# First chunk of a DLRM interaction tower: a bank for each shift, matmuls of unread result, and an earlier row load

## The diff under test

The shift of each of the 7 units of chunk 0 gets a bank of its own; the first four are issued before any sum, and the others after the sums of units 0 to 2. Matmuls whose result nobody reads are added: 5 instead of 4 behind the first shifts, 2 after each of the sums of units 3 to 5, and 4 after the last. x1_lo of chunk 0 is written in two parts, the first 128 columns alone, and the first tile of layer 1 waits for that part only. SP loads x0 of chunk 1 before it stores the rows by d, no longer after it.

```diff
--- before.py
+++ after.py
@@ -99,7 +99,9 @@
...
-BUSY_TURNED, BUSY_FIRST = 4, 4
+BUSY_TURNED, BUSY_FIRST, BUSY_SUM, BUSY_LAST = 4, 5, 2, 4
+
+SHIFTS_AHEAD = 4
...
@@ -282,6 +284,8 @@
         z_cross_in = sem("z_cross_in")
...
         x1_hi_set = sem("x1_hi_set")
+
+        x1_head = sem("x1_head")
         x1_done = sem("x1_done")
...
         bank_done = sem("bank_done")
@@ -311,6 +315,8 @@
...
         spare_banks = (ps_t[5], ps_y)
+
+        shift_banks = (ps_t[5], ps_y, ps_t[0], ps_t[1], ps_t[2], ps_t[3], ps_t[4])
         top2_banks = ((ps_t[4], ps_t[5]), (ps_x1, ps_t[0]))
...
@@ -529,8 +535,8 @@
...
             next_ids(1)
+            load_x0(0, 1)
             store_by_d(0)
-            load_x0(0, 1)
             load_x0_t(0, 0)
...
             for c in range(1, CHUNKS):
@@ -877,8 +883,15 @@
                 cols = slice(c * CHUNK, (c + 1) * CHUNK)
...
+                    lo = 0
+                    if once(chunk) and chunk == 0:
+                        lo = P
+                        dve.wait_ge(x1_hi_set, 1)
+                        dve.scalar_tensor_tensor(x1_lo[:, 0:P], ps_x1[:, 0:P], b0_sb[:, 0:1],
+                                                 x1_hi[:, 0:P].bitcast(F32), ALU.add, ALU.subtract).then_inc(x1_head, 1)
+                        cols = slice(P, CHUNK)
                     dve.wait_ge(x1_hi_set, chunk + 1)
-                    dve.scalar_tensor_tensor(x1_lo[:, cols], ps_x1[:, :], b0_sb[:, 0:1], x1_hi[:, cols].bitcast(F32),
+                    dve.scalar_tensor_tensor(x1_lo[:, cols], ps_x1[:, lo:], b0_sb[:, 0:1], x1_hi[:, cols].bitcast(F32),
                                              ALU.add, ALU.subtract).then_inc(x1_done, 1)
...
                                       ps_x1[:, :].rearrange("p (b d) -> p b d", d=D), AX.X,
@@ -969,7 +982,7 @@
                 if t >= Z_RING:
...
                 dve.wait_ge(selected, m + 1)
-                dve.tensor_tensor(z[:, t % Z_RING, :], spare_banks[m % 2][0:PAIRS, :], x0_copies[:, 0, :],
+                dve.tensor_tensor(z[:, t % Z_RING, :], shift_banks[m][0:PAIRS, :], x0_copies[:, 0, :],
                                   ALU.mult).then_inc(z_set, 1)
...
             def first_low_parts(m):
@@ -1117,7 +1130,9 @@
             def block_of(k, first, prepares):
...
                     s, q = divmod(p, BANKS)
-                    if q == 0 and s % TPC == 0:
+                    if first and p == 0:
+                        pe.wait_ge(x1_head, 1)
+                    elif q == 0 and (s % TPC == 0 or first and s == 1):
                         pe.wait_ge(x1_done, 2 * (CHUNKS * k + s // TPC) + 1)
...
                     w = FIELDS_OF[q] * H
@@ -1147,18 +1162,18 @@
                     pe.wait_ge(w1_split, m - 1)
...
                           start=True, stop=True).then_inc(w1_seen, 1)
-            def busy(n):
+            def busy(n, to):
...
                 for _ in range(n):
-                    pe.matmul(ps_x1[:, :], w0_hi[:, 0, :], w1_hi[0:PAIRS, 0:CHUNK], start=True, stop=True)
+                    pe.matmul(to[:, :], w0_hi[:, 0, :], w1_hi[0:PAIRS, 0:CHUNK], start=True, stop=True)
...
             pe.wait_ge(last_split, 6)
-            busy(BUSY_TURNED)
+            busy(BUSY_TURNED, ps_x1)
             pe.wait_ge(first_lo_set, ETR)
...
                 ins = pe.matmul(fields_bank[0:PAIRS, :], select_left, part, start=(x == 0), stop=(x == 1))
@@ -1167,11 +1182,11 @@
             def first_shift(m):
...
                 t = FIRST_UNITS[m]
-                if m > 1:
-                    pe.wait_ge(z_set, m - 1)
-                else:
+                if m < len(spare_banks):
                     pe.wait_ge(w1_split, W1_PIECES - 1 + m)
-                to = spare_banks[m % 2][0:PAIRS, :]
+                if m == UNITS - 1:
+                    pe.wait_ge(first_left_set, 1)
+                to = shift_banks[m][0:PAIRS, :]
                 shifts = select[:, COPIES * t:COPIES * (t + 1), :].rearrange("p s j -> p (s j)")
...
                 pe.matmul(to, shifts, first_lo, start=False, stop=True).then_inc(selected, 1)
@@ -1186,17 +1201,20 @@
                     pe.matmul(ps_x1[:, :], w0_lo[:, t, :], z_hi[:, b, :], start=False, stop=False)
...
-            first_shift(0)
-            first_shift(1)
-            busy(BUSY_FIRST)
+            for m in range(SHIFTS_AHEAD):
+                first_shift(m)
+            busy(BUSY_FIRST, ps_x1)
             for m in range(UNITS):
-                if m + 2 < UNITS:
-                    first_shift(m + 2)
                 first_sum(m)
+                if m + SHIFTS_AHEAD < UNITS:
+                    first_shift(m + SHIFTS_AHEAD)
+                elif m < UNITS - 1:
+                    busy(BUSY_SUM, shift_banks[0])
             pe.wait_ge(z_cross_in, 16)
...
             pe.wait_ge(w1_split, W1_PIECES)
+            busy(BUSY_LAST, shift_banks[0])
             block_of(0, True, True)
...
```

## The computation

```python
def _cin_layer(X0, Xi, W, b):          # X0 [B,39,16], Xi [B,Fi,16], W [128, 39*Fi]
    Wr = W.reshape(H, F0_, Fi)
    return jnp.einsum('hjk,bjd,bkd->bhd', Wr, X0, Xi) + b[None, :, None]
...
for W, b in Ws:                         # three layers
    Xi = _cin_layer(X0, Xi, W, b)
    res.append(Xi.sum(axis=2))
...
h = jnp.concatenate([z, dense_ctx], axis=1)
h = jnp.maximum(h @ W_top1 + b_top1, 0.0)
h = jnp.maximum(h @ W_top2 + b_top2, 0.0)
y = h @ W_top3
```

## The kernel as it stood

| what | value |
|---|---|
| time, median of 3 | 1300.88 us (1298.23 to 1301.72) |
| time of the profiled execution | 1302.08 us |
| span of the profiled execution | 1300.3 us |
| PE busy | 1225.9 us (94%) |
| DVE busy | 1121.9 us (86%) |
| ACT busy | 1032.3 us (79%) |
| POOL busy | 904.7 us (70%) |
| first PE instruction | 43.74 us |
| first matmul of layer 1 (L1127) | 74.38 us |
| mean granted TensorE clock | 0.99 |

### Profiler output for the unedited kernel

How to read it: one execution, slowest core, us unless ns; L and a number is a source line. 1 busy time by engine, 2 the same in 40 slices (tenths; PEclk the granted TensorE clock), 3 DMA queues, 4 the chain that set the end, 5 groups by cost and what they waited for, 6 DMA issues and landing times. The chain is left out here.

```text
span 1300.3 us, 26523 instructions
## 1 busy us (share of the span) xinstructions
PE 1225.9 (94%) x5812; PEld 980.2 (75%) x5812; DVE 1121.9 (86%) x2799; ACT 1032.3 (79%) x3023; POOL 904.7 (70%) x798
## 2 busy tenths in 40 slices
PE   0699999999999999999999998999999999999999
PEld 0367777878778877888778886888778788888676
DVE  0379999899988998899987999789988999989980
ACT  3168888799877888789887898789887999889872
POOL 7689778785887768786787769866787855535420
PEclk9989999999999999999999999999999999999999
DMA  7143342223322332223322333223422333211100
GB/s 241 31 90 83 79 83 66 56 75 80 79 62 51 78 81 65 63 55 91 77 64 47 84 80 67 66 53 81 82 65 48 78 78 84 61 50 44 38 17 1
DMA packets 161652, 90.17 MB, mean 69 GB/s; under 512 B 121594, under 2 KB 128334, under 8 KB 161233
## 3 DMA queue, kind: packets, MB, share of 16 engines
q1 hardware_dynamic: 149456, 83.25, 25.3%
q0 software_dynamic: 12032, 5.13, 3.1%
HBM read 21.20 MB, written 5.12 MB: 20 GB/s over the span
## 5 line engine op out<-in xcount | busy, mean ns | idle before, releaser
L761 ACT ACTIVATE terms<-ps_t,x_t 128x128 f32<-128x128 f32 x2560 | 849.6, 558 | 131.4 <-PE ps_t L1129 76.8
L921 DVE SCALAR_TENSOR_TENSOR dve_sum<-ps_t,x_t,dve_sum 128x128 f32<-128x128 f32 x1920 | 540.8, 343 | 59.5 <-PE ps_t L1129 54.0
L1127 PE MATMUL ps_t<-w_hi,x_hi 128*128 128x512 f32 (+1 forms) x1280 | 515.6, 403 | 19.0 <-issue 9.3
L1128 PE MATMUL ps_t<-w_lo,x_hi 128*128 128x512 f32 (+1 forms) x1280 | 502.4, 392 | 0.0
L1129 PE MATMUL ps_t<-w_hi,x_lo 128*128 128x512 f32 (+1 forms) x1280 | 501.7, 392 | 0.0
L379 POOL TENSOR_TENSOR z_lo<-z,z_hi 117x512 fp32r<-117x512 f32 (+1 forms) x216 | 280.7, 1300 | 247.9 <-ACT z_hi L699 246.1
L896 DVE TENSOR_REDUCE x<-terms 128x64 f32<-128x1408 f32 x256 | 411.8, 1609 | 0.0
L572 POOL DMA_INDIRECT emb<-in_tbl,ids_cur x273 | 266.9, 978 | 59.3 <-issue 44.5
L1127 PEld LDWEIGHTS ps_t<-w_hi,x_hi 128*128 128x128 f32 x1280 | 243.3, 190 | 78.8 <-issue 13.2
L1129 PEld LDWEIGHTS ps_t<-w_hi,x_lo 128*128 128x128 f32 x1280 | 243.2, 190 | 52.4
L1128 PEld LDWEIGHTS ps_t<-w_lo,x_hi 128*128 128x128 f32 x1280 | 244.1, 191 | 49.9
(11 more groups left out here) (147 smaller groups left out, 691.2 us busy)
## 6 DMA issues: line engine op xcount, KB each, us to landing
x_shifted<-x SPq DMA_DIRECT2D x651, 78.0 KB
x_copies<-x SPq DMA_DIRECT2D x93, 78.0 KB
emb<-in_tbl,ids_cur POOLq DMA_INDIRECT x273
x_diag<-rows_by_d SPq DMA_DIRECT2D x256, 9.8 KB
y_sb<-in_w SPq DMA_DIRECT2D x1, 2496.0 KB, 10.2
w_sb<-in_w SPq DMA_DIRECT2D x1, 2496.0 KB, 16.1
rows_by_d<-emb_by_d SPq DMA_DIRECT2D x8, 312.0 KB, 2.2
x_t<-rows_by_d SPq DMA_DIRECT2D x32, 78.0 KB, 2.2
```

The lines of the kernel that those rows point to most:

```text
L761: ins = act.activation(terms[:, s % 2, :, JB * n + x], ps_t[place_of("bank", p)][:, H * x:H * (x + 1)], ACT.Copy, scale=x0_t[:, s, j:j + 1])
L921: dve.scalar_tensor_tensor(to, t_j, x0_t[:, s, j:j + 1], b1_sb[:, :] if n == 0 else mine, ALU.mult, ALU.add).then_inc(dve_steps, 1)
L1127: pe.matmul(ps, x1_hi[:, cols], w1_hi[:, js], start=True, stop=False)
L1128: pe.matmul(ps, x1_hi[:, cols], w1_lo[:, js], start=False, stop=False)
```

## Forecast, written ahead of the run

PE bounds the whole run; the DVE, ACT and PE chain the first chunk, POOL and transfers the second. Gains of 3.1 and 2.6 us make 5.7; waits leave 2.7 us: 1298.2 us, between 1294.8 and 1301.2.

## Timing with the edit

New time over old: 1.0027, so close to no change.

| | median | range | runs |
|---|---|---|---|
| before | 1300.91 us | 1295.29 to 1305.11 | 20 |
| changed | 1303.72 us | 1301.66 to 1307.20 | 20 |

The ratio is 1.0027, 95% interval 1.0016 to 1.0038: the change made the kernel slower by 2.8 us. The profiled execution of the changed kernel has a span of 1302.5 us.

The account below looks back on a forecast made before the run.

Parts of the forecast that it names:

- The shifts and the first chunk: First chunk: DVE limited by its own 14 operations, done by about 69.3; layer 1 starts at 71.3 instead of 74.38, 3.1 us.
- The clock: First chunk: if added matmuls keep the clock up, 13 matmuls at clock 0.50 in 5.60 us become 0.23 us each, 2.6 us.
- The feeders of chunk 1: Chunk 1: POOL's product gains only about 1.5 us; PE passes the cross-row sum at most 1.5 to 3 us sooner.
- What is won there should last to the end: From chunk 1's last sum to the kernel's end: the gain stays, 2.7 us less, 1298.2 us.
- Strongest way to the other side: Chunk 1: new waits of 3 to 4 us let the clock fall, worth 5 us: 1303 us; slower given 0.08.

## Looking back

### Why the prediction was wrong

**The main cause.** The kernel became 2.8 us slower (1303.72 against 1300.91 us) because its 11 added matmuls are, with their weight loads, 22 PE instructions ahead of the loop over blocks 1 to 6, and the loop body moved by 22 instructions against the 16 KB blocks in which PE's code is fetched. Fetches then fell onto the small transfer (39 packets of 2 KB, up to 16 landing marks) that brings the cross rows for the last sum of a chunk. In one such transfer the last three packets ended at 3.08 to 3.24 us after the issue, behind a fetch that ran from 1.12 to 2.47 us, where before all had ended by 2.41 us. Over six kernels the last landing mark came later than 3.0 us in 35 of 44 transfers with a fetch between 0.5 and 3.0 us after their issue, and in none of 118 without; 17 of 27 transfers met such a fetch in the changed kernel, 3 of 27 before. PE's waits for this transfer in the looped part grew from 2.9 to 11.2 us. With 22 dummy instructions ahead of all of PE's work and nothing of the change, the kernel took 1305.46 us, 6.5 us more than the one before (ratio 1.0056, 1.0031 to 1.0081) and had the same waits (11.3 us). With the whole change and 234 dummy instructions, which put the loop back to its old place, it took 1297.87 us against 1298.99 us, and the waits were 3.1 us.

The Trainium skill bears on two points of this. Its page "Runtime: NRT & Kernel Launch", section "Instruction fetch mechanics", says that an engine's code is refilled in blocks of 16 KiB, 256 instructions, by the sequencer's own DMA queue; the trace agrees on the size for q8, an instruction queue with 64 packets of 16 KB in the changed kernel. This page of the Trainium skill calls the cost of a block boundary "mostly hidden"; the measurement differs where the fetch meets a transfer that PE waits for, by about 1.1 us each time (3.80 against 2.69 us from issue to sum, means of chunk 0 in blocks 2 to 6). "DMA: Bandwidth & Descriptors" in the Trainium skill, section "Queues, rings and completion order", says that a DMA engine finishes a whole packet of one queue before it turns to another; three late packets behind a 16 KB packet of 1.35 us, and one late landing mark of 16, fit that, but the first of the three started 0.45 us after the fetch had ended, and the traces do not name the DMA engine of a packet, so it is not shown.

Point by point:

- **The shifts and the first chunk: right in mechanism, with some luck in the size.** It was said that DVE's 14 operations would bound the chain and that layer 1 would start at 71.3 us; it started at 71.79 us, 2.6 instead of 3.1 us sooner. 0.7 us of this is an earlier start of DVE's products (59.13 against 59.83 us), which was not forecast and comes before the changed shifts matter, so the chain itself became 1.9 us shorter. DVE needed 9.9 us for its operations, forecast 9.5, and from there to layer 1 it took 2.8 us, forecast 2.0.
- **The clock: right for the two profiles, but smaller as a gain of the change.** The granted clock was 1.00 from 74.4 to 80 us, with 26 matmuls in place of 13, as forecast, and PE was 5.27 us ahead at slot 10 (the first bank of the second tile), against 5.7. But the 10.2 us at half clock that the prediction took from the profile before are not the same in every execution. The unchanged work with 22 dummy instructions had no half clock there and reached slot 40 (the start of chunk 1) 1.83 us before the profiled unchanged kernel; with 150 it had 20.5 us of it, from 63.7 us, and was 5.13 us behind. All three profiled executions with the change were free of it from 57 us to the end of chunk 0. (The dummy instructions themselves lie before 26 us; that they had no part in the clock at 70 us was not tested.) Against the execution that keeps its clock, the change is worth 3.00 - 1.83 = 1.2 us at slot 40 in the changed kernel, 1.1 us with 234 dummies added to it, and with 64 transposes (128 instructions) added it is 0.7 us behind (its lead over the profiled unchanged kernel is 1.08 us). So a gain beyond the clock is not shown.
- **The feeders of chunk 1: right in what bounds it and in the sum, not in where PE waits.** PE was said to be held by the cross rows at the last sum of chunk 1, with 1.5 to 3 us left of 5.7. It was 3.0 us ahead there, but it stood only 0.14 us before that sum. It had lost its lead sooner, in waits for ACT's terms of 0.48 us at 86.58 us and 1.15 us at 100.20 us; before the second, ACT itself had waited 1.79 us for POOL's product. POOL's product of the fifth shift came 2.5 us sooner (86.96 against 89.45 us) and not 1.5; SP's copies came 1.4 us sooner (63.71 against 65.08 us) and not 1.
- **"What is won there should last to the end": the step that failed.** It did last through the straight part of the code and into the loop's first pass, to 2.74 us at slot 220 of layer 1's 1,280. It treated the loop as untouched, since no line of it is in the diff. But its place against the fetch blocks was changed, a term that the prediction did not have, and in blocks 1 to 6 PE lost 6.0 us (2.74 us ahead at slot 220, 3.29 us behind at slot 1120).
- **"Strongest way to the other side": right in direction, not in cause.** 1303 us were named, from a clock that falls in chunk 1. The clock did not fall there: it was 1.00 from 80 to 90 us, and over the whole run the changed kernel had fewer half-clock stretches than before (three of 3.4 us against one of 10.2 and five of 3.4).

Why the slower time is only 2.8 us and not 6.5 is not settled. The unchanged kernel itself took 1300.91 us beside the changed one and 1298.99 us beside the padded ones, which is 1.9 us of the difference; the rest may be a gain of the change against the loss (1305.46 us for the padded kernel without it, 1303.72 us with it; as ratios to the kernel before, 1.0056 against 1.0027, with intervals that overlap). The clock, which is on record for each execution, says where such a gain would lie. The mean granted clock of the unchanged kernel was 0.987 to 0.999 in 31 executions, and its time goes with it: 1296.9 to 1299.5 us in the 14 at 0.995 to 0.997, and 1300.6 to 1305.4 us in the 8 below 0.990. The changed kernel was at 0.992 or more in all its 20, and in the 14 at 0.995 to 0.997 it took 1301.7 to 1304.5 us, 5.6 us more than the unchanged one by the medians. That would mean that at the same clock the change costs nearly what the place costs, and that what it saves is mostly half clock. But these 31 and 20 executions were not timed beside each other, so it is a hint and no proof.

What stays open. Not every fetch near a transfer does harm: a fetch from 1.69 to 2.89 us after the issue left all packets on time in the kernel before, one from 1.68 to 2.65 us in the changed kernel went with a sum at 3.88 us, although its last data packet had ended at 2.17 us (15 of its 16 landing marks came by 2.64 us, the last at 3.83 us). Which of the 16 DMA engines carries a fetch is not in the records, so whether this is what decides was not shown. Nor does the trace name the engine whose code q8 fetches. That it is PE rests on its packets moving with PE's instruction count: 64 in both kernels with 22 instructions ahead of the loop, 19 in both with 150, while q14 stayed at 108 or 109. The place modulo a block is not all of it, since the two kernels at the old place have 55 and 47: there the second pass of the loop had 2 fetches and none, and the third 9 and 2. Nor is it known why a loop does without fetches at one place and not at another; only three places were tried. And how much of the 1.1 us at the old place is gain rather than spread was not settled.

### What to carry to other kernels

Instructions added ahead of a long loop move the whole loop against its fetch blocks, so a change to the prologue can alter the time of code that it does not touch: compare the start of the same instruction in both traces along the run, and if the lead is lost where the diff is silent, look at the instruction queue and at the small transfers that an engine waits for. Before a small change is judged by half a per cent, measure it at two or three places of the loop, by padding where the engine idles, and compare executions of like clock; here the place alone was worth 6.5 us, and the change itself 0.1 and 1.1 us at the two places where it was measured beside the unchanged work, neither of them clear of noise. What the shift hit here is a transfer for which PE already waited 0.68 us.

### What the runs showed of the hardware that was not expected

- One 16 KB instruction packet takes 0.88 to 2.3 us. A 78 KB transfer, whose last landing mark comes 2.0 to 3.0 us after its issue when no such packet is near, had it at up to 4.1 us when one was, and the lateness is in one mark of 16: in the five chunk-0 transfers of blocks 2 to 6 the one before came by 2.83 us.
- With the loop 150 instructions further on, blocks 2 to 6 ran without any 16 KB fetch (19 in the run instead of 55), and the kernel was no faster for it: 1299.49 against 1298.99 us.
- In the unchanged kernel PE stalled by 2.25 to 2.42 us at four of the loop's turns, each time behind two 16 KB fetches of the 5 us ahead of it; that the fetches cause it is inferred, from there being neither with the loop 150 instructions further on. The end of these stalls bought little, since PE then waited for DVE (8.7 us in five waits).
- The clock in the first chunk was different in the three profiles with the old first chunk: none, 10.2 and 20.5 us at half clock, which put the first matmul of layer 1 at 72.74, 74.38 and 81.21 us. These are single executions of three kernels that differ in the padding before 22 us. Between executions of the same kernel the mean granted clock of the whole run was 0.987 to 0.999, with 1303.6 to 1305.4 us in the three at 0.987 and 1295.5 and 1296.8 us in the two at 0.999. "TensorE: Matmul & The Clock Gate" in the Trainium skill, section "Part 1: The HAM clock gate", says that the number of matmuls at the lower clock at a kernel's start differs between runs of one kernel; the 31 executions agree that the clock of one kernel varies, but they do not say at which point of the run.
